# Attention beside two feed-forward blocks: the exponential without a bias operand, attention operands tile-major in DRAM, the first four attention steps inside the last tile, and output projections half a period later

### What does this kernel compute?

```python
def ffn(x, w_gate, w_up, w_down):                # fp4_linear quantises x and w in blocks of 16
    h = silu(fp4_linear(x, w_gate)) * fp4_linear(x, w_up)        # 128 -> 352
    return fp4_linear(h, w_down)                                 # 352 -> 128

def attn(x, W_q, W_k, W_v, W_o):
    q, k = rope(heads(x @ W_q.T)), rope(heads(x @ W_k.T))        # 16 heads of 8
    v = heads(x @ W_v.T)
    weights = softmax(einsum('bhld,bshd->bhls', q, k) / sqrt(8), axis=-1)
    return einsum('bhls,bshd->blhd', weights, v).reshape(B, L, 128) @ W_o.T

x = x + 0.5 * ffn(layernorm(x))
x = x + attn(layernorm(x))
x = x + 0.5 * ffn(layernorm(x))
```

### Which lines change?

- Exponential: exp(s - 28), with the -28 read from a tile of one column, becomes exp(s). `Vop`, its denominator columns with it, is multiplied by 2^-40 instead, and the limit of the rare branch is put accordingly.
- Operands: the DRAM buffer holds, per row, tile after tile of 4 x 128 numbers, so that a load reads and writes one piece of 2,048 bytes per row (512 bytes before). Each tile is stored with 8 DMAs of 64 KB in place of three of 128 KB and two of 64 KB. Still 4 loads each for `Kop` and `Qop`. The heads of a group are taken in another order, and the weights of q, k, v and o are permuted to it on the host.
- Start: the projection and the transposes of the head's last tile come after the scores of steps 0 and 2, and `Vop` of the first four tiles is made ahead of that of the others. The work beside the first units starts 3, 2 and 1 steps later.
- Second half: for nine output tiles, the output projection moves from phases 0 to 6 of the period of 12 phases (6 steps) to phases 8 to 14.

```diff
--- before.py
+++ after.py
@@ -31,15 +31,16 @@
 ROWS = 4 * DH
 RING = 4
 PART = G * 16
-STORES = 5 * 16
+ORDERS = [(0, 0, 0), (0, 1, 1), (0, 2, 0), (0, 3, 1), (1, 0, 0), (1, 1, 1), (1, 2, 1), (1, 3, 0)]
+STORES = 16 * len(ORDERS)
 VG = G * DH
 EPS = 1e-5
 SM_SCALE = 1.0 / float(np.sqrt(DH))
-BOUND = 28.0
-NORM_LIMIT = (BOUND / SM_SCALE) ** 2
+BOUND_BITS = 40
+NORM_LIMIT = (BOUND_BITS * float(np.log(2.0)) / SM_SCALE) ** 2
 PRED = float(np.float32(1.0 - 2.0 ** -24))
 EXP_BITS = 0x7F800000
 HIGH_BITS = 0xFFFFF000
@@ -88,7 +89,7 @@
             return ctx.enter_context(nc.semaphore(name))
-        parts_dram = nc.dram_tensor("parts_dram", [B, 2 * ROWS * H, L], F32, kind="Internal").ap()
+        parts_dram = nc.dram_tensor("parts_dram", [B, 2 * ROWS * G, NT * NG * P], F32, kind="Internal").ap()
         shift_dram = nc.dram_tensor("shift_dram", [2, B * H, L], F32, kind="Internal").ap()
...
@@ -134,8 +134,8 @@
         norms = sb("norms", [P, B * NT, 2 * H])
         V = sb("V", [P, B * NT * D])
-        Kop = sb("Kop", [P, B, NG, L], F32R)
-        Qop = sb("Qop", [P, B, NG, L], F32R)
+        Kop = sb("Kop", [P, B, NT, NG, P], F32R)
+        Qop = sb("Qop", [P, B, NT, NG, P], F32R)
         Vop = [sb(f"Vop{i}", [P, NT, G, 32]) for i in range(2)]
         prob = sb("prob", [P, 2, G, QC])
         Osb = sb("Osb", [P, 2, QC])
...
@@ -440,22 +440,20 @@
-            i, cols = b * NT + t, slice(t * P, (t + 1) * P)
+            i, cols = b * NT + t, slice(t * NG * P, (t + 1) * NG * P)
             r = i % RING
-            dst = parts_dram[b, :, cols].rearrange("(q s p) n -> p q s n", q=2, s=4)
+            dst = parts_dram[b, :, cols].rearrange("(q s e) (k n) -> q e k s n", q=2, s=4, k=NG)
             sp.wait_ge(low_ready, i + 1)
-            sp.dma_start(dst[:, 0, 0:2], partsT[:, r, 0]).then_inc(parts_stored[r], 16)
-            sp.dma_start(dst[:, 1, 0:2], partsT[:, r, 1]).then_inc(parts_stored[r], 16)
-            sp.dma_start(dst[:, 0, 2:4], partsT[:, r, 0]).then_inc(parts_stored[r], 16)
-            for k in range(2):
-                sp.dma_start(dst[:, 1, 3 - k], partsT[:, r, 1, k]).then_inc(parts_stored[r], 16)
+            for q, s, k in ORDERS:
+                sp.dma_start(dst[q, :, :, s], partsT[:, r, q, k]).then_inc(parts_stored[r], 16)
             sp.wait_ge(parts_stored[r], STORES * (i // RING + 1))
-        def load(sp, operand, qk, b, cols, sem):
-
-            view = parts_dram[b, qk * ROWS * H:(qk + 1) * ROWS * H, cols].rearrange("(r k m) n -> m r k n", k=NG, m=G)
+        def load(sp, operand, qk, b, first, last, sem):
+
+            view = parts_dram[b, :, first * NG * P:last * NG * P].rearrange("(q r m) c -> q m r c", q=2, m=G)
             for m in range(G):
-                sp.dma_start(operand[32 * m:32 * m + ROWS, b, :, cols].bitcast(F32), view[m]).then_inc(sem, 16)
+                dst = operand[32 * m:32 * m + ROWS, b, first:last].rearrange("r t k n -> r (t k n)")
+                sp.dma_start(dst.bitcast(F32), view[qk, m]).then_inc(sem, 16)
         def w_transpose(pe, i, bank):
...
@@ -496,6 +494,10 @@
         START = {FIRST + UNITS + k: UNITS * NT + 1 + 6 * k for k in range(LAST - F2)}
+        HEADS_AT = [NT + 1, (UNITS + 1) * NT]
+
+        LATER = [3, 2, 1] + [0] * (UNITS - 3)
+
         TURN_LATE = {UNITS + 2: 19, UNITS + 5: 23}
         misc = ps[3]
@@ -507,6 +509,12 @@
             return [p for p, start in START.items() if 2 * start + phase == e]
+        def first_phases(e):
+
+
+
+            return [(u, n) for u, later in enumerate(LATER) for n in [e - 2 * (u * NT + later)] if 0 <= n < 2 * NT]
+
         def outputs(p):
             i = p - (MIXED - 2)
@@ -514,7 +522,7 @@
         def late_outputs(p):
-            i = p - (MIXED - 1)
+            i = p - (MIXED - 2)
             return [i] if 3 <= i < 3 * QT else []
         def turn_step(u):
@@ -534,39 +542,39 @@
             sp.dma_start(wd_sb[:, :], wd).then_inc(w_loaded, 16)
             load_x(1)
             def one_tile(b, t):
-                cols = slice(t * P, (t + 1) * P)
                 d_store(sp, b, t)
-                load(sp, Kop, 1, b, cols, first_loaded[b] if t < QT else keys_loaded[b][t - QT])
+                load(sp, Kop, 1, b, t, t + 1, first_loaded[b] if t < QT else keys_loaded[b][t - QT])
                 if t < QT or b:
-                    load(sp, Qop, 0, b, cols, first_loaded[b] if t < QT else second_loaded[b])
+                    load(sp, Qop, 0, b, t, t + 1, first_loaded[b] if t < QT else second_loaded[b])
             def by_heads(b):
...
-            load(sp, Qop, 0, 0, slice(QC, L), second_loaded[0])
+            load(sp, Qop, 0, 0, QT, NT, second_loaded[0])
...
@@ -612,12 +619,21 @@
                 if t >= 3:
                     d_low(g, t - 3)
+            def first_v(first, last):
+
+                g.wait_ge(v_copied, last)
+                src = V[:, first * D:last * D].rearrange("p (t m k d) -> p t m k d", t=last - first, m=G, k=NG)[:, :, :, 0]
+                return g.tensor_tensor(Vop[0][:, first:last, :, 0:DH], src,
+                                       bound[:, 0:1].unsqueeze(2).unsqueeze(3).to_broadcast([P, last - first, G, DH]), ALU.mult)
+
             over_tiles(g, tile_step, 1, NT - 2)
             tile_step(NT - 2, 0)
             tile_step(NT - 1, 1, last=True)
+            first_v(0, QT).then_inc(vop_started, 1)
+            d_low(g, NT - 3)
+            d_low(g, NT - 2)
             d_squares(g, NT - 1, 1)
-            for t in range(NT - 3, NT):
-                d_low(g, t)
+            d_low(g, NT - 1)
             def group_v(u):
@@ -625,16 +641,13 @@
                 g.wait_ge(pv_done, (u - 1) * NT + SLOTS)
                 b, k = u // UNITS, u % NG
-                src = V[:, b * NT * D:(b + 1) * NT * D].rearrange("p (t h d) -> p t h d", t=NT, h=H)[:, :, k * G:(k + 1) * G]
-                ones = one[:, 0:1].unsqueeze(2).unsqueeze(3).to_broadcast([P, NT, G, DH])
-                g.tensor_tensor(Vop[u % 2][:, :, :, 0:DH], src, ones, ALU.mult).then_inc(vop_ready, 1)
-
-            g.wait_ge(v_copied, NT)
-            g.tensor_copy(Vop[0][:, :, :, 0:DH], V[:, 0:NT * D].rearrange("p (t h d) -> p t h d", t=NT, h=H)[:, :, 0:G]
-                          ).then_inc(vop_ready, 1)
+                src = V[:, b * NT * D:(b + 1) * NT * D].rearrange("p (t m k d) -> p t m k d", t=NT, m=G, k=NG)[:, :, :, k]
+                scale = bound[:, 0:1].unsqueeze(2).unsqueeze(3).to_broadcast([P, NT, G, DH])
+                g.tensor_tensor(Vop[u % 2][:, :, :, 0:DH], src, scale, ALU.mult).then_inc(vop_ready, 1)
+
+            first_v(QT, NT).then_inc(vop_ready, 1)
             for e in range(2 * STEPS):
-                u, n = e // (2 * NT), e % (2 * NT)
-                if u < UNITS:
+                for u, n in first_phases(e):
                     p = FIRST + u
                     if n == 1:
                         for i in outputs(p - 1):
@@ -645,7 +658,10 @@
                         rstd_1(p + 1, (p + 1) % 2)
                     if n == 12:
                         d_squares(g, p - 1, (p - 1) % 2)
-                if 0 < u <= UNITS and n == 2:
+                    if n == 2 and u:
+                        d_low(g, NT - 1 + u)
+                u, n = e // (2 * NT), e % (2 * NT)
+                if u == UNITS and n == 2:
                     d_low(g, NT - 1 + u)
                 if n == (13 if u + 1 == UNITS else 3) and u + 1 < B * UNITS:
                     if u + 1 == UNITS:
@@ -653,7 +669,7 @@
                     group_v(u + 1)
                 if u == UNITS and n == 1:
                     rstd_1(F2 + 2, 0)
-                for p in at_phase(e, 6):
+                for p in at_phase(e, 14):
                     for i in late_outputs(p):
                         rstd_1(F2 + i, i % 2)
             for i in range(3 * QT, B * NT):
...
@@ -754,14 +770,14 @@
             def last_of_head():
+                d_high(v, NT - 3)
+                d_high(v, NT - 2)
                 d_rope(v, 0, NT - 1, NT - 1, 1, ps[3][:, 1, :])
-                d_high(v, NT - 3)
                 d_norms(v, NT - 1, NT - 1, 1)
             b_products(v, NT, 0, ps[0][:, 0, :], ps[0][:, 1, :])
             c_apply(v, NT, NT - 1, 1)
             ab_quantise(v, NT, 0, NT + 1, 1, between=last_of_head)
-            d_high(v, NT - 2)
             d_high(v, NT - 1)
             v.wait_ge(consts_set, CONSTS)
@@ -781,10 +797,9 @@
                                 ALU.mult).then_inc(o_chain, 1)
                 v.wait_ge(o_chain, 2 * u + 2)
                 at = (b * NT + half * QT) * D
-                dst = A[:, at:at + QT * D].rearrange("p (t c) -> p t c", t=QT)[:, :, k * VG:(k + 1) * VG]
-                v.scalar_tensor_tensor(out=dst.bitcast(U32), in0=attn[:, :, :, :].rearrange("p t h d -> p t (h d)").bitcast(U32),
-                                       scalar=bounded[:, b:b + 1].bitcast(U32), in1=dst.bitcast(U32),
-                                       op0=ALU.bitwise_and, op1=ALU.bitwise_or).then_inc(attn_ready, 1)
```

(118 more changed lines are left out.)

6 lines of the change are left out of this document (3 added, 3 removed).

### Where does the old version spend its time?

How to read it: one execution, slowest core, us unless ns; L and a number is a source line. 1 busy time by engine, 2 the same in 40 slices (tenths; PEclk the granted TensorE clock), 3 DMA queues, 4 the chain that set the end, 5 groups by cost and what they waited for, 6 DMA issues and landing times.

```text
span 464.0 us, 6630 instructions
## 1 busy us (share of the span) xinstructions
PE 382.6 (82%) x2191; PEld 156.5 (34%) x2191; DVE 298.5 (64%) x1031; ACT 302.1 (65%) x372; POOL 69.9 (15%) x157
## 2 busy tenths in 40 slices
PE   0368568559699999999999999999999999996753
PEld 0234234323132433323333333333333333332432
DVE  5899999873537466464755655665556655566795
ACT  1121122146579889898898989898998989983120
POOL 5012322331020211202211110010100101000100
PEclk9985875757879999999999999999999999998587
DMA  5000033343620311213121120000000010000000
GB/s 171 0 1 0 2 114 113 108 137 92 161 74 23 92 40 54 61 31 90 35 58 53 42 73 21 1 0 2 1 1 1 0 47 6 1 6 8 6 6 17
DMA packets 37424, 20.28 MB, mean 44 GB/s; under 512 B 3403, under 2 KB 36491, under 8 KB 37387
## 3 DMA queue, kind: packets, MB, share of 16 engines
q1 hardware_dynamic: 36811, 19.43, 14.3%
q10 hardware_dynamic: 576, 0.39, 0.3%
HBM read 10.37 MB, written 9.44 MB: 43 GB/s over the span
## 4 chain that ended last, share of the span: by engine, by line
PE 54%; ACT 15%; DVE 13%; SPq 8%; issue 4%; DMA 4%; POOL 1%; DVEq 0%; ACTq 0%; POOLq 0%
PE ps L1113 19%; ACT prob L935 14%; PE ps L1095 13%; SPq L458 5%; PE ps L344 4%; PE ps L301 4%; PE ps L298 4%; DMA parts_dram<-partsT 3%; PE ps L333 2%; PE ps L379 2%; PE ps L1121 2%; DVE bscale L231 1%; PE ps L471 1%; SPq L447 1%; DMA X<-x 1%
## 5 line engine op out<-in xcount | busy, mean ns | idle before, releaser
L935 ACT ACTIVATE prob<-ps,minus_bound 128x1024 f32<-128x1024 f32 x256 | 269.1, 1115 | 43.6 <-PE ps L1095 42.0
L1113 PE MATMUL ps<-prob,Vop 128*32 128x512 f32 x1024 | 139.9, 619 | 0.8 <-issue 0.8
L1095 PE MATMUL ps<-Qop,Kop 32*128 32x512 f32 x512 | 101.0, 509 | 17.9 <-ACT prob L935 12.0
L1095 PEld LDWEIGHTS ps<-Qop,Kop 32*128 32x128 f32 x512 | 41.9, 186 | 146.4 <-ACT prob L935 118.6
L350 DVE SCALAR_TENSOR_TENSOR X<-ps,X 128x128 f32<-128x128 f32 x32 | 9.3, 290 | 51.7 <-PE ps L344 51.5
L344 PE MATMUL ps<-wdT,hT 128*128 128x128 f32 (+1 forms) x192 | 33.9, 320 | 6.4 <-ACT hT L215 6.4
L284 POOL TENSOR_TENSOR rstd<-moments,eps 128x1 f32<-128x1 f32 x48 | 9.2, 191 | 190.9 <-DVE moments L479 126.6
L298 PE MATMUL ps<-wguT,xT 128*128 128x352 f32 x64 | 32.2, 590 | 3.9 <-ACT xT L215 3.8
L215 ACT COPY xT<-ps 128x128 f32<-128x128 f32 x21 | 5.6, 267 | 45.0 <-PE ps L371 27.2
L1113 PEld LDWEIGHTS ps<-prob,Vop 128*32 128x32 f32 x1024 | 20.4, 109 | 40.5 <-issue 36.0
L344 PEld LDWEIGHTS ps<-wdT,hT 128*128 128x128 f32 (+1 forms) x192 | 28.1, 220 | 13.0 <-ACT hT L215 10.4
(11 more groups left out here) (93 smaller groups left out, 460.5 us busy)
## 6 DMA issues: line engine op xcount, KB each, us to landing
parts_dram<-partsT SPq DMA_DIRECT2D x48, 128.0 KB, 1.9
Kop<-parts_dram SPq DMA_DIRECT2D x64, 64.0 KB, 2.2
Qop<-parts_dram SPq DMA_DIRECT2D x48, 64.0 KB, 2.3
parts_dram<-partsT SPq DMA_DIRECT2D x32, 64.0 KB, 1.7
X<-x SPq DMA_DIRECT2D x2, 512.0 KB, 6.0
Qop<-parts_dram SPq DMA_DIRECT2D x4, 256.0 KB, 5.0
out<-X SPq DMA_DIRECT2D x1, 512.0 KB, 2.9
out<-X SPq DMA_DIRECT2D x8, 64.0 KB, 1.6
```

Of the source, the lines that this page charges most:

```text
L935: a.activation(prob[:, step % SLOTS, 2 * pr:2 * pr + 2, :], ps[pr][:, :, :], ACT.Exp, bias=minus_bound[:, 0:1], scale=SM_SCALE).then_inc(p ...
L1095: last = pe.matmul(ps[pr][:, q, :], Kop[r0:r0 + ROWS, b, k, st * P:(st + 1) * P], Qop[r0:r0 + ROWS, b, k, half * QC:(half + 1) * QC], star ...
L1113: last = pe.matmul(ps[2][32 * j:32 * j + 32, u % 2, :], Vop[u % 2][:, st, j, :], prob[:, step % SLOTS, j, :], start=(st == 0), stop=(st == ...
```

### How fast was the old version?

| | |
|---|---|
| time, median of 3 runs | 465.7 us (464.46 to 467.63) |
| the profiled execution's own time | 465.86 us |
| its span in the trace | 464.0 us |
| mean granted TensorE clock | 0.905 |
| TensorE busy | 382.6 us (82%) |
| ScalarE busy | 302.1 us (65%) |
| VectorE busy | 298.5 us (64%) |
| GpSimd busy | 69.9 us (15%) |

### What was expected?

The prediction took SyncE's queue as the bound up to step 7, then TensorE and ScalarE handing each other work. Sum: 465.7 - 5 (exponential) - 1.5 (projections) + 2 (queue) = about 461 us, 8 times in 10 between 453 and 469.

### Did it help?

New time over old: 1.0107, so slower.

The kernel after takes 469.99 us (median of 4 runs, 469.3 to 471.12) beside 465.08 us before (four runs by now, 465.7 with the first three); the ratio is 1.0107, with a 95% interval of 1.0073 to 1.0142. It is slower by about 5 us, where 4.7 us faster was forecast (461 beside 465.7), and 1 us above the upper end of the range.

The account below looks back on a forecast made before the run.

Parts of the forecast that it names:

- The bound: Up to step 7 SyncE's queue sets the pace, working without a pause from 58.49 us until tile 7's keys at 121.7.
- the queue's term: SyncE's queue, eight tiles: three more stores a tile cost 10 us, cheaper loads return 8 us, 2 us net loss.
- The prediction's way to a slower kernel: SyncE's queue: loads stay at 0.62 us, new stores cost that too, 15 to 19 us more; near 475 us, chance 0.12.
- The exponential's gain: ScalarE's exponential without bias operand: about 80 ns less each, 160 ns a pair, 30 pairs on the chain, about 5 us.
- The start: First four steps: may begin a microsecond or two sooner, but gain nothing unless the queue ends earlier.
- The projections: Second half: moving nine projections from heavy steps to steps with little beside them evens out TensorE's load, 1 to 2 us gained.

### Why was the prediction wrong: the queue's stores were priced at those of the kernel before?

**The main cause.** The kernel is slower because the queue that stores and loads the attention's operands sets when step 7 of the attention can begin, and the new layout makes that queue 13 us longer. With the new layout put alone into the kernel before, it took 476.3 us in place of 465.7. With the old layout put back into the kernel after, it took 459.0 us in place of 470.0. That is 10.6 to 11.0 us, more than the whole of the measured loss of 5 us. In the kernel after, the scores of step 7 begin at 136.2 us instead of 123.4:

```profile
134.15 1.99 DMA Kop<-parts_dram
136.13 0.04 issue
136.18 0.80 PE ps L1114 x3
```

This is the chain of waits of the kernel after: from a landing of keys straight to TensorE's scores. From 58 us to there SyncE's queue only issues, or waits 1.4 to 3.4 us a tile for its own stores to land, so every store that is added shows. Step 7 came 12.6 us later with the new layout alone, and 2 us of them came back by step 16. There TensorE had worked at a granted clock of 0.50 for 9.9 us in the kernel before, for 3.4 us in that one; that this is the reason is not shown.

**The bound was right.** The prediction said that the queue bounds everything up to step 7, and that an earlier start of the first four steps gains nothing unless the queue ends earlier. With the old layout in the kernel after, step 0 began at 97.0 us instead of 99.3, and step 7 at 123.5 instead of 124.2: of 2.3 us won at the start at most 0.8 were left. Even these are within the scatter, as with the same new start and the old phases of the projections step 7 began at 126.3 us. One reading was not exact: the prediction let the queue work without a pause. In the kernel before it stood 1.3 us in each tile until the stores had landed, and the chain of waits from 67 to 124 us gives this 21.1%. It made no difference, since an issue more shifts such a wait and does not fill it.

**The failed step: the queue's term.** The prediction took three more stores a tile at 0.4 us each, 10 us, less 8 us for cheaper loads, and came to 2 us. The loads were nearly right: 0.43 us each was measured, the pause of 0.04 us behind it included, 0.45 assumed, and they gave back 9 us. The stores were not. A tile's stores went from 2.7 to 5.1 us, 19 us over eight tiles. The prediction priced the three added stores only, by the first store of all, which meets an idle queue. Yet a store behind another took 0.45 to 0.51 us before (the first of a tile, behind loads, 0.59), and all eight now have a new form at 0.60 us. With eight stores of the old form in the kernel before, a tile's stores took 3.9 us and the kernel 474.3 us. So half of the added time is the number of stores and half their form. The prediction's way to a slower kernel named this cost (new stores at 0.62 us each, 15 to 19 us more on the queue), but with loads that stay as dear, and a kernel slower by over 1% got a chance of 0.12.

The Trainium skill, "Perfetto Trace Analysis", section "What 'DMA-bound' means", lists as one bound the sequencer of the issuing engine, seen as a track full of DMA slices. The trace agrees: 5.07 us of stores and 3.5 us of loads in a tile of 10.0 us, the rest the wait for landings. The page adds that large descriptors are what matters in that case. Read as long pieces, this is not borne out by the traces for the time of an issue. The last loads of `Qop` in batch 0 move 256 KB each, before in pieces of 2,048 bytes, four a row, after in one piece of 8,192 bytes a row. First the kernel before, then the kernel after:

```profile
121.76 2.52 SPq L458 DMA_DIRECT2D Qop<-parts_dram  x4
Qop<-parts_dram SPq DMA_DIRECT2D x4, 256.0 KB, 5.0
...
134.61 1.81 SPq L456 DMA_DIRECT2D Qop<-parts_dram  x4
Qop<-parts_dram SPq DMA_DIRECT2D x4, 256.0 KB, 4.6
```

Each took 0.60 us before, as the 64 KB loads with four pieces of 512 bytes a row did, and 0.42 us after, as the 64 KB loads with one piece of 2,048 bytes a row do. So in these traces neither the bytes nor the length of a piece set the price of an issue, but the pieces per row did; and the new stores go to DRAM four pieces a row (0.60 us), the old ones one a row (0.43 us with eight of them).

**The exponential's gain was right in kind and put at half of what it was.** 80 ns for the operand were forecast, and the exponential fell from 1,115 to 1,026 ns, 89 ns. The Trainium skill, "ScalarE: Activation LUTs", section "What ACT_TABLE_LOAD costs", gives about 93 ns for each pointer operand, and the trace agrees. But the forecast counted 30 pairs, the chain's share, and 5 us; with this exponential alone the kernel took 455.5 us, 10.2 us less. The chain showed two pairs in eight steps, and the steps got shorter by 0.72 us, as much as four pairs. Rows of the kernel before show where others can be: scores with nothing to wait for, then scores that began and waited inside the row, and the piece of the chain for these:

```profile
211.50 0.51 PE L1095 MATMUL ps<-Qop,Kop 32*128 32x512 f32 x4
...
212.04 2.12 ACT L935 ACTIVATE prob<-ps,minus_bound 128x1024 f32<-128x1024 f32 x2 [0.93 <-PE ps L1095]
...
213.91 0.81 PE L1095 MATMUL ps<-Qop,Kop 32*128 32x512 f32 x4
...
213.98 0.74 PE ps L1095 x3
```

The four products of 213.91 take 0.81 us instead of 0.51, as their second pair needs a bank that ScalarE reads until 214.16 us. The chain books that time as TensorE. That such rows hold exactly the two missing pairs is argued from their durations and not tested. Nor is all of the 10.2 us the shorter exponential: steps 16 to 126 got 8.9 us shorter, and steps 7 to 15 2.4 us (24.4 to 22.0), where 1.9 us also came with the new layout alone, with the exponential as it was. Against this, step 7 had begun 1.2 us later in the profiled execution. Here are the stretches at the lower clock behind step 7's scores, in the kernel before and with the new exponential (columns: PE, PEld, DVE, ACT, POOL busy, clock, DMA share, GB/s):

```profile
123.40:133.30 9.90, 9.90 (x45) 3.36 (x45) 2.41 (x7) 6.62 (x7) 1.30 (x2) 0.50 0.57 141
...
124.60:128.50 3.90, 3.89 (x18) 1.07 (x18) 0.00 (x0) 2.21 (x3) 0.00 (x0) 0.50 1.01 216
```

**The start cost 3.4 us that the prediction did not have.** The kernel before with the new exponential took 455.5 us; with the whole new start beside it 458.8 us; with only the work beside the first units 3, 2 and 1 steps later 458.0 us. So 2.6 of the 3.4 us come with the delay. Work that TensorE does while it would wait for keys costs nothing; put behind the wait it is paid, and from step 7 to step 16 it was 25.0 us in place of 22.0. Part of these 3.0 us can be the clock: TensorE was at 0.50 behind step 7's scores for 6.4 us with the delay and 3.9 without. The two kernels with the whole new start and the old layout, at 0.50 for 3.4 us each, took 23.9 and 23.6 us there, 1.6 to 1.9 more than without the new start. What the other 0.8 us are is open, and the runs do not part it from noise.

**The projections gave nothing.** 1 to 2 us were forecast; the kernel with old layout took 458.97 us with the later phases and 458.81 us with the old ones. A period of six steps, in which one tile's output projection is done, is 14.07 us in both. What the relieved steps won, the steps that took the work over lost.

**The sum by measured terms:** +10.6 (layout) - 10.2 (exponential) + 3.4 (start) + 0.2 (projections) = +4.0 us, where 4.9 us were measured (4.3 against the 465.7 us that four of these runs had beside them). Beside the forecast, the layout was 9 us worse, the start 3.4 us and the projections 1.7 us, and the exponential 5 us better, which hid part of the other three errors in the total.

### What carries over to other kernels?

Before changing how a transfer is cut, add up the issues on its queue: their number, and the time of one behind another of the same form, not of the first one on an idle queue. If that queue never waits for data from elsewhere, each added issue delays the consumer in full, whatever the bytes do. Put independent work into a wait that will stay, not behind it. And count what a shorter operation is worth by the length of a whole period of the loop, since the chain of waits can hide a wait inside a row of the waiting engine.

### What did the runs show of the hardware?

- The time of an issue on SyncE's queue, behind another of its form, went with the pieces per row and not with bytes: 64 KB stores of 128 rows in one piece each 0.43 us (0.45 to 0.51 behind a 128 KB one), 128 KB stores of 128 rows in two pieces 0.47 to 0.50 us, 64 KB stores of 32 rows in four pieces 0.60 us, loads of 32 rows in four pieces 0.60 us at 64 KB and at 256 KB, loads of 32 rows in one piece 0.42 us at 64 KB and at 256 KB. Each is followed by a pause of 0.04 us.
- An exponential of 128x1024 without its bias column is 89 ns shorter, and a pair of them 0.18 us (2.12 to 1.94 us): the overlap of the two, 0.11 us, stayed.
- In the kernel after TensorE waited for keys from 113.9 to 119.8 us, and its granted clock was 0.50, the lower level of 1.2 GHz, from 116 to 139.9 us, with two more such waits in it (the row below has the columns of the rows above); eight products with `Vop` took 1.94 us there against 1.06 us later. In the kernel before the clock was 0.65 from 120 to 130 us and 0.84 from 130 to 140.

```profile
124.00:140.00 16.00, 8.69 (x33) 2.10 (x29) 1.99 (x6) 4.23 (x5) 0.83 (x3) 0.50 0.53 132
```

- In two of the eight tiles of the kernel after the first load waited 0.9 and 2.0 us longer for the stores to land than in the others. No run tells why.
